# A cross-attention phase with keys and values made in a stage ahead of its blocks

**Trace summary.** The page is one execution under the profiler, slowest core; times in us unless marked ns, Lnnn a source line. Parts: engine busy times, 40 slices in busy tenths (PEclk is TensorE's granted clock), DMA queues, the critical chain, the costliest instruction groups (busy, mean ns, idle before and its releaser), DMA issues. The chain is left out here.

```text
span 4062.7 us, 84878 instructions
## 1 busy us (share of the span) xinstructions
PE 3672.1 (90%) x35600; PEld 2962.7 (73%) x35600; DVE 2677.7 (66%) x4597; ACT 1640.4 (40%) x1937; POOL 762.1 (19%) x599
## 2 busy tenths in 40 slices
PE   6999999999999599999996999999999950299999
PEld 5777777777777477777775788887888840288887
DVE  3777777777677467766676666655666657667666
ACT  3333333333332233333332344435888865433332
POOL 1333333333333111111110000001221100022222
PEclk9999999999999799999997999999999975599999
DMA  2111111111110212222222433335888879855552
GB/s 79 37 39 48 38 39 37 49 39 39 39 38 31 96 51 77 71 68 71 68 71 88 149 139 148 140 119 216 317 302 308 306 305 416 325 205 211 214 205 75
DMA packets 165160, 539.60 MB, mean 133 GB/s; under 512 B 31328, under 2 KB 31328, under 8 KB 136416
## 3 DMA queue, kind: packets, MB, share of 16 engines
q1 hardware_dynamic: 164832, 534.85, 36.1%
HBM read 325.08 MB, written 209.72 MB: 132 GB/s over the span
## 5 line engine op out<-in xcount | busy, mean ns | idle before, releaser
L1895 PE MATMUL dn_acc<-ffn_wd_hi,dn_o_hi 128*128 128x512 f32 x768 | 299.9, 391 | 53.6 <-DVE dn_o_lo L1924 53.6
L1275 PE MATMUL ga_acc<-ffn_xt_hi,ffn_wg_hi 128*128 128x512 f32 x768 | 308.7, 402 | 0.6 <-DVE ffn_wg_lo L1370 0.6
L1522 PE MATMUL up_acc<-ffn_xt_hi,ffn_wu_hi 128*128 128x512 f32 x768 | 300.1, 391 | 6.8 <-PEq L1173 6.8
L516 POOL TENSOR_SCALAR_AFFINE_SELECT a_p_t<-a_p_t 128x1024 f32<-128x1024 f32 x128 | 197.7, 1567 | 556.4 <-ACT a_p_t L442 556.4
L1275 PE MATMUL ga_acc<-ffn_xt_hi,ffn_wg_lo 128*128 128x512 f32 x768 | 302.1, 393 | 0.0
L1275 PE MATMUL ga_acc<-ffn_xt_lo,ffn_wg_hi 128*128 128x512 f32 x768 | 301.5, 393 | 0.0
L1522 PE MATMUL up_acc<-ffn_xt_lo,ffn_wu_hi 128*128 128x512 f32 x768 | 299.9, 390 | 0.0
L1895 PE MATMUL dn_acc<-ffn_wd_hi,dn_o_lo 128*128 128x512 f32 x768 | 299.7, 390 | 0.0
L1522 PE MATMUL up_acc<-ffn_xt_hi,ffn_wu_lo 128*128 128x512 f32 x768 | 299.7, 390 | 0.0
L1895 PE MATMUL dn_acc<-ffn_wd_lo,dn_o_hi 128*128 128x512 f32 x768 | 299.7, 390 | 0.0
L1395 DVE TENSOR_REDUCE ffn_gate_max<-ga_stage 128x1 f32<-128x512 f32 x192 | 131.5, 685 | 215.3 <-ACT ga_stage L1322 215.2
(11 more groups left out here) (271 smaller groups left out, 9603.4 us busy)
## 6 DMA issues: line engine op xcount, KB each, us to landing
gate<-ga_stage SPq DMA_DIRECT2D x48, 1024.0 KB, 3.9
up_g_in<-gate SPq DMA_DIRECT2D x48, 1024.0 KB, 8.0
up<-up_stage SPq DMA_DIRECT2D x48, 1024.0 KB, 3.9
ffn_u_in<-up SPq DMA_DIRECT2D x48, 1024.0 KB, 19.5
ffn_u_in<-up SPq DMA_DIRECT2D x14, 3072.0 KB, 10.8
silu<-up_h_int SPq DMA_DIRECT2D x48, 512.0 KB, 4.9
silu_abs<-up_h_abs SPq DMA_DIRECT2D x48, 512.0 KB, 6.2
pt_h_abs<-silu_abs SPq DMA_DIRECT2D x48, 512.0 KB, 19.6
```

Of the source, the lines that this page charges most:

```text
L516: nc.gpsimd.affine_select(out=keys, in_=keys, compare_op=ALU.is_ge, fill=0.0, base=(1 - g) * S, pattern=[[0, HG * K], [1, S]], channel_mul ...
L1275: mm = nc.tensor.matmul(acc[:, n % 4, :], w[:, k, j * P:(j + 1) * P], x[:, k, :], start=(k == 0 and m == 0), stop=(k == K - 1 and m == 2))
L1522: mm = nc.tensor.matmul(acc[:, n % 8, :], w[:, k, j * P:(j + 1) * P], x[:, k, :], start=(k == 0 and m == 0), stop=(k == K - 1 and m == 2))
L1895: mm = nc.tensor.matmul(acc[:, n % 4, :], o[:, n % 2, j, :], w[:, j, :], start=(j == 0 and m == 0), stop=(j == J - 1 and m == 2))
```

**Timings so far.**

| | us |
|---|---|
| time, median of 3 runs (lowest to highest) | 4062.35 (4061.18 to 4068.65) |
| the profiled execution: time | 4064.47 |
| the profiled execution: span | 4062.7 |
| PE busy over the span | 3672.1 (90%) |
| DVE busy over the span | 2677.7 (66%) |
| mean granted TensorE clock, share of full speed | 0.956 |
| first weight load of the cross phase issued at | 1375.3 |
| first `turn_x` of the cross phase at | 1398.3 |
| last Q matmul of the cross phase begins at | 2116.6 |

**Reference program.**

```python
# x: 16 x 512 x 512, ctx: 16 x 77 x 512, mask: 16 x 512 x 77
q = split_heads(x @ Wq + bq, 8)
k = split_heads(ctx @ Wk + bk, 8)
v = split_heads(ctx @ Wv + bv, 8)
scores = einsum('bhtd,bhTd->bhtT', q, k) / sqrt(64)
probs = softmax(where(mask, scores, -1e30), axis=-1)
summed = einsum('bhtT,bhTd->bhtd', probs, v)   # merged heads, rows without any key set to 0
x = layernorm(x + summed @ Wo + bo)
```

**Change tried.** All of it is in `cross_phase` and in the host's layout of the contexts. A first stage holds the weight split and makes K and V for all 16 contexts, which stay in SBUF (`k_all`, `v_all`). K is now projected already transposed, with the columns of four contexts (4 x 78) as the moving operand, so `turn_k` and the copy `k_move` are gone; V is projected as before, one context at a time, into banks of its own. The same stage turns x of blocks 0 and 1, projects Q of block 0 whole and half of block 1. Weights are split in the order K, V, Q, O, and there is no block boundary between the split and the first matmuls. In the blocks, x is turned and split two blocks ahead and Q is projected in the order 2, 3 (block b+1), 0, 1 (block b+2), one piece a tile. TensorE's and SP's instructions are written out for all blocks; ACT, DVE and POOL keep a loop.

```diff
+        k_all, v_all = sb("k_all", [P, K, NB, C]), sb("v_all", [C, NB, XH, HD])
...
+        def fetch_x(sp, b):
+            wait(sp, s["x_turned"], b * 4)
+            sp.dma_start(x_in[:, :, :], x1[bass.ds(b, 1), :, :, :].rearrange("b p t d -> p (b t) d")).then_inc(x_loaded, 16)
...
+        def turn_x(pe, c, k):
+            if k == 0:
+                pe.wait_ge(x_loaded, c * 16 + 16)
+            if k < 2:
+                wait(pe, s["q_done"], c * 4 - 1 + k)
+            else:
+                pe.wait_ge(s["xt_lo_done"], c * 4 + k - 1)
+            for t in range(4):
+                mm = nc.tensor.transpose(wide[:, k % 2, t * P:(t + 1) * P], x_in[:, t, k * P:(k + 1) * P], ident[:, :])
+            mm.then_inc(s["x_turned"], 1)
+
+        def project_q(pe, c, f):
+            if f < 2:
+                pe.wait_ge(s["xt_lo_done"], c * 4 + 4)
+            else:
+                pe.wait_ge(s["q_done"], c * 4 + f - 1)
+            for k in range(K):
+                for n, (a, x) in enumerate(((wq[0], xt_hi), (wq[0], xt_lo), (wq[1], xt_hi))):
+                    mm = nc.tensor.matmul(wide[:, f % 2, :], a[:, k, f * P:(f + 1) * P], x[:, k, :],
+                                          start=(k == 0 and n == 0), stop=(k == K - 1 and n == 2))
+            mm.then_inc(s["q_mm"], 1)
+
...
+        with ExitStack() as first:
+            raw = first.enter_context(nc.sbuf_tensor("x_raw", [P, 2, K, D], F32))
+            c_in = first.enter_context(nc.sbuf_tensor("x_c_in", [P, 2, K, 4, CP], F32))
+            c_hi = first.enter_context(nc.sbuf_tensor("x_c_hi", [P, 2, K, 4, CP], F32R))
+            c_lo = first.enter_context(nc.sbuf_tensor("x_c_lo", [P, 2, K, 4, CP], F32R))
+            k_acc = first.enter_context(nc.psum_tensor("x_k_acc", [P, 2, 512], F32))
...
+                def project_k(g):
+                    pe.wait_ge(c_lo_done, g + 1)
+                    if g == 0:
+                        pe.wait_ge(w_lo_done, WK)
+                    for f in range(K):
+                        i = g * K + f
+                        if i >= 2:
+                            pe.wait_ge(k_done, i - 1)
+                        for k in range(K):
+                            for n, (a, x) in enumerate(((wk[0], c_hi), (wk[0], c_lo), (wk[1], c_hi))):
+                                mm = nc.tensor.matmul(k_acc[:, i % 2, 0:4 * CP], a[:, k, f * P:(f + 1) * P], x[:, g % 2, k, :, :].rearrange("p b c -> p (b c)"),
+                                                      start=(k == 0 and n == 0), stop=(k == K - 1 and n == 2))
+                        mm.then_inc(k_mm, 1)
+
+                def project_v(g):
+                    if g == 0:
+                        pe.wait_ge(w_lo_done, WV)
+                    for j in range(4):
+                        i = g * 4 + j
+                        if i >= 2:
+                            pe.wait_ge(v_done, i - 1)
+                        for k in range(K):
+                            for n, (x, a) in enumerate(((c_hi, wv[0]), (c_lo, wv[0]), (c_hi, wv[1]))):
+                                mm = nc.tensor.matmul(v_acc[0:C, i % 2, :], x[:, g % 2, k, j, 0:C], a[:, k, :],
+                                                      start=(k == 0 and n == 0), stop=(k == K - 1 and n == 2))
+                        mm.then_inc(v_mm, 1)
+
+                project_k(0)
+                turn_x(pe, 0, 0)
+                turn_x(pe, 0, 1)
+                project_v(0)
+                turn_x(pe, 0, 2)
+                turn_x(pe, 0, 3)
+                project_k(1)
+                pe.wait_ge(w_lo_done, WQ)
+                for f in range(K):
+                    project_q(pe, 0, f)
+                turn_x(pe, 1, 0)
+                project_v(1)
+                turn_x(pe, 1, 1)
+                project_k(2)
+                turn_x(pe, 1, 2)
+                turn_x(pe, 1, 3)
+                project_v(2)
+                project_q(pe, 1, 0)
+                project_k(3)
+                project_q(pe, 1, 1)
+                for g in range(4, G):
+                    project_v(g - 1)
+                    project_k(g)
+                project_v(G - 1)
...
+                def k_out(g):
+                    for f in range(K):
+                        i = g * K + f
+                        act.wait_ge(k_mm, i + 1)
+                        nc.scalar.activation(k_all[:, f, 4 * g:4 * g + 4, :], k_acc[:, i % 2, 0:4 * CP].rearrange("p (b c) -> p b c", b=4)[:, :, 0:C],
+                                             ACT.Identity, bias=bk_c[:, f:f + 1]).then_inc(k_done, 1)
...
+                def v_out(g):
+                    for j in range(4):
+                        i = g * 4 + j
+                        dve.wait_ge(v_mm, i + 1)
+                        nc.vector.tensor_tensor(v_all[:, i, :, :], v_acc[0:C, i % 2, :].rearrange("c (h d) -> c h d", h=XH),
+                                                bv_b[0:C, :].rearrange("c (h d) -> c h d", h=XH), ALU.add).then_inc(v_done, 1)
...
-                        load_c(b + 1)
+                    if t == 0 and more:
+                        fetch_m(sp, b + 1)
+                    if t == 0 and further:
+                        fetch_x(sp, b + 2)
...
-            batches(sp, NB, emit)
+            for b in range(NB):
+                emit(b, b % 2, b == 0, b + 1 < NB, b + 2 < NB)
...
-            pe.wait_ge(s["pool_consts"], 2)
-            turn_x(0, 0)
-            turn_x(0, 1)
-            for t in range(4):
-                prepare(0, t)
             scores(0, 0, 0, 0)
-
-            def emit(b, u, first, last):
+            for b in range(NB):
+                u, more, further = b % 2, b + 1 < NB, b + 2 < NB
                 for t in range(4):
                     n = b * 4 + t
-                    r = t % 2
-                    turn_p(n, r)
+                    turn_p(n, t % 2)
                     if t < 3:
                         scores(n + 1, b, u, t + 1)
-                    elif not last:
+                    elif more:
                         scores(n + 1, b + 1, 1 - u, 0)
-                    attend(n, r, b, u)
-                    if t == 0 and not last:
-                        turn_x(b + 1, 0)
-                        turn_x(b + 1, 1)
-                    if not (first and t == 0):
+                    attend(n, t % 2, b, u)
+                    if t == 1 and more:
+                        project_q(pe, b + 1, 3)
+                    if t == 1 and further:
+                        turn_x(pe, b + 2, 0)
+                    if t == 2 and further:
+                        turn_x(pe, b + 2, 2)
+                        turn_x(pe, b + 2, 3)
+                    if n >= 1:
                         project_o(n - 1)
-                    if not last:
-                        prepare(b + 1, t)
-
-            batches(pe, NB, emit)
+                    if t == 0 and more:
+                        project_q(pe, b + 1, 2)
+                    if t == 1 and further:
+                        turn_x(pe, b + 2, 1)
+                    if t >= 2 and further:
+                        project_q(pe, b + 2, t - 2)
             project_o(N - 1)
...
-            for k in range(K):
-                x_low(0, k)
-            c_low(0)
-            dve.wait_ge(s["consts_loaded"], 64)
-            nc.vector.tensor_scalar(bq_c[:, :], bq_c[:, :], SCALE, None, ALU.mult).then_inc(s["bias_scaled"], 1)
-            mask_out(0, 0)
-            v_out(0, 0)
             shift(0, 0)
             normalise(0, 0, 0, 0, 0)
 
-            def emit(b, u, first, last):
+            def emit(b, u, first, more, further):
                 for t in range(4):
                     n = b * 4 + t
                     r = t % 2
-                    if not (last and t == 3):
+                    if more or t < 3:
                         shift(n + 1, 1 - r)
                     if not (first and t < 2):
                         norm(n - 2, r, b * 32 - 16 if t < 2 else b * 32)
-                    if not (last and t == 3):
+                    if more or t < 3:
                         c, cu, ct = (b, u, t + 1) if t < 3 else (b + 1, 1 - u, 0)
                         normalise(n + 1, 1 - r, c, cu, ct)
-                    if t == 0 and not last:
-                        x_low(b + 1, 0)
-                        x_low(b + 1, 1)
                     o_low(n)
+                    if t == 2 and further:
+                        x_low(dve, b + 2, 2)
+                        x_low(dve, b + 2, 3)
                     if not (first and t == 0):
                         add(n - 1, 1 - r)
-                    if not last:
-                        if t == 0:
-                            x_low(b + 1, 2)
-                            x_low(b + 1, 3)
-                            c_low(b + 1)
-                        elif t == 2:
-                            mask_out(b + 1, 1 - u)
-                        elif t == 3:
-                            v_out(b + 1, 1 - u)
-
-            batches(dve, NB, emit)
+                    if t == 1 and further:
```

(217 more changed lines are left out.)

60 lines of the change are left out of this document (removed).

**Outcome.** About level: a run takes 0.23% more time than it did.

The changed kernel takes 4072.23 us (median of 8 runs, 4067.95 to 4079.20) against 4064.76 us for the kernel before in the same comparison: ratio 1.0023, 95% interval 1.0012 to 1.0034. It is slower by about 0.2%, where 4000 us was forecast.

What follows compares the result with a forecast made beforehand. TensorE was taken to bound the cross phase, with VectorE's slack of about 12 us a block not used up. Savings of 20 + 16 + 15 + 11 = 62 us gave 4062 - 62 = 4000 us, range 3978 to 4022.

Steps and rivals of the forecast that it cites:

- a wait of TensorE for the low half of x: Cross phase, before the second pair of transposes: 20.3 us of waiting in 15 blocks, nearly all expected to go.
- shorter K matmuls: K projection: 12 matmuls a block stay, now of 312 columns, each 85 ns less than a 512-column one; 16 us.
- the transposing back of K: Removed with the wait behind it: 0.94 us from K's first transpose to the next Q matmul, 15 us in 16 blocks.
- an earlier start: Start of the phase: TensorE may begin about 11 us earlier, with a context group split behind it.
- The step that failed: Turning x two blocks ahead puts a whole output projection between, so nearly all of the 20.3 us low-half wait goes.
- 12 us a block: VectorE's slack in the cross phase, about 189/15.5; shorter blocks take about 4 us of it, so TensorE stays the bound.
- third term: Transposing K back and the wait behind it, 0.94 us to the next Q matmul: 15 us saved in 16 blocks.
- a few microseconds at the start: Possible loss to a slow clock at TensorE's early start; a few microseconds might instead be gained from written-out blocks.
- The rival named in the prediction: TensorE's written-out program starves for instructions or meets new waits on two shared banks: 5 us a block, 4080 us; slower 0.03.

**Why the prediction was wrong.**

The forecast was a gain of 62 us from four terms: a wait of TensorE for the low half of x (20 us), shorter K matmuls (16), the transposing back of K (15) and an earlier start (11). The kernel got 7.5 us slower instead (4064.76 to 4072.23 us).

**The main cause: the change made TensorE's work in the blocks shorter, but put x's high and low halves and the Q copy where ScalarE and VectorE, working in program order, reach them too late.** TensorE waited 37.5 us for the low halves and 18.6 us for the Q copy. With these freed (x's halves ahead in both programs, two buffers for the attention output's parts), and with the mask made two tiles earlier because with x's halves freed alone TensorE waited about 0.9 us a block for it, the same changed kernel took 3989.86 us, 82 us less.

**The step that failed** was "with x turned two blocks ahead a whole output projection stands between, and I expect nearly all of it to go". The old wait went, but the Q projection got a new one of 2.67 us a block for the same kind of data. Only one output projection (about 3 us) lies between the second pair of transposes and the Q projection that needs them; that it is for a block two ahead does not lengthen this distance. In VectorE's program softmax, layer norm and normalisation of the tile stand in front of the low halves, and it was busy with them until 1732.56 while TensorE wanted the halves at 1732.2. In ScalarE's program the high halves, from which the low ones are made, stand behind `o_high` (its copy of the attention output's high part), which waits for that same output projection; they began at 1732.80. With the high halves moved ahead of `o_high` and the low ones ahead of the normalisation, they were there in time and the run took 4030.85 us; with the low ones only moved between the normalisation and `o_low` (VectorE's low part of the attention output), 1.61 us of wait stayed and it took 4040.18 us. To move VectorE's alone was not tried.

**VectorE's slack was read as a mean.** "12 us a block" was right as an average of the kernel before, but it says nothing of the place: in one block after the change VectorE sat idle 2.43 us in the second tile and 4.40 us behind the third, and only 0.37 us where the halves were due. That it stayed unbound on average is true: with the waits gone it was busy 83% of the time beside a TensorE at 100%.

**The second wait was not seen at all**: 1.33 us a block before the transposes, for a copy of Q that stood behind `o_high` in ScalarE's order, while `o_high` waited for an output projection queued on TensorE behind the very Q projection to be copied. ScalarE sat idle 4.80 us, 3.3 of them with that copy's input ready. The Trainium skill, "TensorE: Matmul & The Clock Gate", section "Architectural detail", says that ScalarE and VectorE work strictly first in, first out; the trace agrees, with those 4.80 us. The forecast's third term had such a wait in it: of the 0.94 us that were read as the price of transposing K back, 0.51 were a wait for a copy of Q. Two buffers for the attention output's parts removed the new wait and the run took 4039.97 us. To copy Q earlier without relieving VectorE made it worse, 4090.24 us: the wait for the low halves grew to 3.19 us, and behind it nearly every such projection ran at the slow clock from end to end.

**The clock was taken for a few microseconds at the start.** Behind nine of the 14 waits for the low halves the granted clock fell: matmuls of 0.63 instead of 0.39 us, a projection of 4.0 to 4.5 us where behind the other five it took about 2.9 (about 13 us in all, summed over the trace). So the losses in the trace are 37.5 us for x's low halves, 18.6 for the copy of Q, 13 for the clock, and about 7 us (estimate: 28 restarts of 0.25) to refill the pipeline: 76 us, most of the 82 us that freeing them gave back.

**What was right:** the terms, as far as rows show them. The start came 10.9 us earlier, the 312-column matmul took 309 ns, no transpose of K is left, and with the new waits removed the time was 3989.86 us, 77 us below the 4066.79 us of the kernel before in that comparison; the forecast's 62 us were in reach. Where the other 15 us come from was not measured. The rival named in the prediction, at 5 us a block, was a written-out program starved for instructions or new waits on the shared banks. Its second half came true: both new waits are at a shared bank that was not yet copied out (the longer one is for the data too), and with what they drew they cost about 76 / 14 = 5.4 us a block. Nothing starved: with the waits gone TensorE was busy 449.57 of 450 us.

**What to carry to other kernels.**

When work is moved on the bounding engine, write down for each of its pieces when the helping engines can have its input ready, by walking their programs in order from the last thing that they wait for; "two blocks ahead" is no distance if only one piece of 3 us lies between producer and consumer. Slack belongs to a place in the program: a mean of 12 us a block can go with none in the tile that needs it. And free the latest engine first: removing a wait in front of it, without letting it end earlier, only moves the wait.

**What the runs showed of the hardware.**

TensorE's granted clock fell in the middle of dense work after short waits, but not after all of them. From 1550 to 2000 us its mean was 1.00 with a wait of mostly 1.61 us a block, 0.97 with 2.67 us and 0.92 with 3.19 us, and the matmuls behind the longer waits ran for a while at the lower level (1.2 GHz; 0.63 us against 0.39 at 2.4 GHz). The Trainium skill, "TensorE: Matmul & The Clock Gate", section "Part 1: The HAM clock gate", tells of these two levels and that activity releases the full one; the trace agrees with 0.63 and 0.39 us. The length of the wait alone does not settle it. Waits of 2.67 us in the kernel after lowered the clock in nine blocks, and in four they left it at 1.00, as a wait of 2.82 us did in a fifth; waits of 2.29 to 2.51 us, in the kernel with two buffers for the attention output's parts, lowered it in eight blocks of 14. The kernel before shows it once, behind a wait of 2.02 us at 1763.67, where the granted clock from 1763 to 1766.5 us was 0.69, and not behind the 1.68 us of the block before it; two waits of 2.21 and 2.08 us, in the kernel with x's low halves right behind the normalisation, left it up. Why, no run here shows. So a wait can cost more than its own length: where the clock fell behind 2.67 us, the projection took 1.2 to 1.6 us longer than where it did not, and 2.4 us longer behind 3.19 us.
